# Longer rows for x, wk and wv, and a last FFN block normalised by ScalarE with the last tile in quarters

## The diff under test

In DRAM x is laid out by block and partition, wk and wv by partition, so that consecutive slices of 128 features are contiguous in a partition's row; the x tiles in SBUF get the block as an outer dimension. The loads of block 0 are cut into chunks of 1, 1, 2, 4, 4, 2, 1 and 1 slices instead of 1, 1, 1, 1, 2, 2, 2, 2, 2, 1 and 1. In the last FFN block ScalarE normalises tiles 0 to 6 whole, in two halves, and VectorE computes their shift later, after the statistics of the next tile's first half. The last tile is multiplied and added in four quarters of 512 columns; VectorE normalises its first 1280 columns and ScalarE the other 768. The diff, cut to its core:

```diff
@@ -35,11 +35,11 @@
-    xT = nc.dram_tensor("xT", [D, S], F32, kind="ExternalInput").ap()
+    xT = nc.dram_tensor("xT", [S // B, 128, DC, B], F32, kind="ExternalInput").ap()
...
-    wk = nc.dram_tensor("wk", [D, GW], F32, kind="ExternalInput").ap()
-    wv = nc.dram_tensor("wv", [D, GW], F32, kind="ExternalInput").ap()
+    wk = nc.dram_tensor("wk", [128, DC, GW], F32, kind="ExternalInput").ap()
+    wv = nc.dram_tensor("wv", [128, DC, GW], F32, kind="ExternalInput").ap()
@@ -71,8 +71,8 @@
-    xq = at("xq", [128, DC, Q], BF16, 0)
-    xo = at("xo", [128, DC, Q], BF16, 32)
+    xq = at("xq", [128, 2, DC, B], BF16, 0)
+    xo = at("xo", [128, 2, DC, B], BF16, 32)
@@ -99,7 +99,8 @@
     b1b = at("b1b", [128, D], F32, 48)
     def xs(dc, lo, n):
-        return xq[:, dc, lo:lo + n] if lo < Q else xo[:, dc, lo - Q:lo - Q + n]
+        b, lo = lo // B, lo % B
+        return (xq if b < 2 else xo)[:, b % 2, dc, lo:lo + n]
     def kr(g, kc):
         return kv[:, g, 0, kc * 128:(kc + 1) * 128]
@@ -110,7 +111,7 @@
-    CH0 = [(i, 1) for i in range(4)] + [(i, 2) for i in range(4, 14, 2)] + [(14, 1), (15, 1)]
+    CH0 = [(0, 1), (1, 1), (2, 2), (4, 4), (8, 4), (12, 2), (14, 1), (15, 1)]
@@ -133,6 +134,9 @@
+    F2_LAST = 2 * (NT * NS - 1)
+    LCUT = 1280
@@ -304,7 +308,7 @@
-            for t in range(NT):
+            for t in range(NT - 1 if ns == NS - 1 else NT):
@@ -320,6 +324,12 @@
                             mm = T.matmul(bank(4 + 2 * dh + nb), dg[c][:, t * 128:(t + 1) * 128], w1s[c][:, o:o + B],
                                           start=c == 0, stop=c == NCK - 1)
                     mm.then_inc(f2_mm, 1)
+        for qn in range(4):
+            e.wait_ge(f2_add, F2_LAST - 1 + qn // 2)
+            for c in range(NCK):
+                mm = T.matmul(bank(4 + qn), dg[c][:, Q - 128:Q], w1s[c][:, qn * B:(qn + 1) * B],
+                              start=c == 0, stop=c == NCK - 1)
+            mm.then_inc(f2_mm, 1)
 
     def act(e):
         SC = nc.scalar
@@ -391,11 +401,13 @@
                 SC.activation(dg[c].ap(), PT[c % 2].ap(), AF.Gelu,
                               bias=b0fm[:, ns * NCK + c:ns * NCK + c + 1]).then_inc(gelu, 1)
         for t in range(NT):
-            ln_rstd(NT + t)
-            e.wait_ge(ln_nm, NT + t + 1)
-            e.wait_ge(a_rstd, NT + t + 1)
-            SC.activation(r[t][:, 1024:2048], r[t][:, 1024:2048], AF.Identity, bias=nmr[:, NT + t:NT + t + 1],
-                          scale=rstd[:, NT + t:NT + t + 1]).then_inc(o_act, 1)
+            k = NT + t
+            ln_rstd(k)
+            e.wait_ge(ln_nm, k + 1)
+            e.wait_ge(a_rstd, k + 1)
+            for lo, hi in ((0, 1024), (1024, D)) if t < NT - 1 else ((LCUT, D),):
+                SC.activation(r[t][:, lo:hi], r[t][:, lo:hi], AF.Identity, bias=nmr[:, k:k + 1],
+                              scale=rstd[:, k:k + 1]).then_inc(o_act, 1)
 
     def den_ln(e, u):
         e.wait_ge(den_mm, u + 1)
@@ -484,16 +496,18 @@
         fold(NU - 1)
         normalise(NU - 1)
 
-        def stats(k, t, col):
-            for i in (col // B, col // B + 1):
-                DV.bn_stats(stt[:, t, 6 * i:6 * i + 6], r[t][:, i * B:(i + 1) * B]).then_inc(ln_st, 1)
-            if col:
-                e.wait_ge(ln_st, 2 * (NT + t + 1) if k < NT else 4 * (k + 1))
-                DV.bn_aggr(mv[:, k, :], stt[:, t, :]).then_inc(ln_mv, 1)
-                e.wait_ge(a_rstd, k + 1)
-                e.wait_ge(ln_mv, k + 1)
-                DV.scalar_tensor_tensor(nmr[:, k:k + 1], mv[:, k, 0:1], -1.0, rstd[:, k:k + 1],
-                                        ALU.mult, ALU.mult).then_inc(ln_nm, 1)
+        def stats(t, i):
+            DV.bn_stats(stt[:, t, 6 * i:6 * i + 6], r[t][:, i * B:(i + 1) * B]).then_inc(ln_st, 1)
+
+        def aggr(k):
+            e.wait_ge(ln_st, 2 * (NT + k + 1) if k < NT else 4 * (k + 1))
+            DV.bn_aggr(mv[:, k, :], stt[:, k % NT, :]).then_inc(ln_mv, 1)
+
+        def shift(k):
+            e.wait_ge(a_rstd, k + 1)
+            e.wait_ge(ln_mv, k + 1)
+            DV.scalar_tensor_tensor(nmr[:, k:k + 1], mv[:, k, 0:1], -1.0, rstd[:, k:k + 1],
+                                    ALU.mult, ALU.mult).then_inc(ln_nm, 1)
 
         for j in range(2 * NT):
             p, t = divmod(j, NT)
@@ -503,14 +517,18 @@
                 e.wait_ge(d_r[t], 16)
             DV.tensor_add(half, PT[j % 2].ap(), half).then_inc(r_add, 1)
             e.wait_ge(r_add, j + 1)
-            stats(t, t, p * 1024)
+            stats(t, 2 * p)
+            stats(t, 2 * p + 1)
             if p:
+                aggr(t)
+                shift(t)
                 if t >= 2:
                     e.wait_ge(x_tr, 2 * (t - 1))
                 DV.tensor_scalar(xbf[t % 2].ap(), r[t].ap(), mv[:, t, 0:1], rstd[:, t:t + 1],
                                  ALU.subtract, ALU.mult).then_inc(x_bf, 1)
         for ns in range(NS):
-            for t in range(NT):
+            last = ns == NS - 1
+            for t in range(NT - 1 if last else NT):
                 if ns == 0:
                     e.wait_ge(b1a, t + 1)
                 for dh in range(2):
@@ -520,12 +538,28 @@
                     if ns:
                         e.wait_ge(f2_add, i - 2 * NT + 1)
                     DV.tensor_add(half, half, PT[2 + dh].ap()).then_inc(f2_add, 1)
-                    if ns == NS - 1:
+                    if last:
                         e.wait_ge(f2_add, i + 1)
-                        stats(NT + t, t, dh * 1024)
-                if ns == NS - 1:
-                    DV.tensor_scalar(r[t][:, 0:1024], r[t][:, 0:1024], mv[:, NT + t, 0:1], rstd[:, NT + t:NT + t + 1],
-                                     ALU.subtract, ALU.mult).then_inc(o_dve, 1)
+                        stats(t, 2 * dh)
+                        stats(t, 2 * dh + 1)
+                        if t and dh == 0:
+                            shift(NT + t - 1)
+                if last:
+                    aggr(NT + t)
+        t, k = NT - 1, 2 * NT - 1
+        for qn in range(4):
+            quarter = r[t][:, qn * B:(qn + 1) * B]
+            e.wait_ge(f2_mm, F2_LAST + qn + 1)
+            e.wait_ge(f2_add, F2_LAST - 2 * NT + 2)
+            DV.tensor_add(quarter, quarter, bank(4 + qn)).then_inc(f2_add, 1)
+            e.wait_ge(f2_add, F2_LAST + qn + 1)
+            stats(t, qn)
+            if qn == 0:
+                shift(k - 1)
+        aggr(k)
+        shift(k)
+        DV.tensor_scalar(r[t][:, 0:LCUT], r[t][:, 0:LCUT], mv[:, k, 0:1], rstd[:, k:k + 1],
+                         ALU.subtract, ALU.mult).then_inc(o_dve, 1)
 
     def pool(e):
         GP = nc.gpsimd
@@ -534,14 +568,13 @@
             return src[dc * 128:(dc + n) * 128, lo:hi].rearrange("(a p) c -> p a c", p=128)
 
         for i, (dc, n) in enumerate(CH0):
-            GP.dma_start(out=xq[:, dc:dc + n, 0:B], in_=rows(xT, dc, n, 0, B)).then_inc(d_in0[i], 16)
-            GP.dma_start(out=wvs[:, dc:dc + n, :], in_=rows(wv, dc, n, 0, GW)).then_inc(d_in0[i], 16)
-            GP.dma_start(out=wks[:, dc:dc + n, :], in_=rows(wk, dc, n, 0, GW)).then_inc(d_in0[i], 16)
+            GP.dma_start(out=xq[:, 0, dc:dc + n, :], in_=xT[0, :, dc:dc + n, :]).then_inc(d_in0[i], 16)
+            GP.dma_start(out=wvs[:, dc:dc + n, :], in_=wv[:, dc:dc + n, :]).then_inc(d_in0[i], 16)
+            GP.dma_start(out=wks[:, dc:dc + n, :], in_=wk[:, dc:dc + n, :]).then_inc(d_in0[i], 16)
         for b in range(1, 4):
-            dst, lo = (xq, b * B) if b < 2 else (xo, (b - 2) * B)
             for i in range(4):
-                GP.dma_start(out=dst[:, 4 * i:4 * i + 4, lo:lo + B],
-                             in_=rows(xT, 4 * i, 4, b * B, (b + 1) * B)).then_inc(d_x[b - 1][i], 16)
+                GP.dma_start(out=(xq if b < 2 else xo)[:, b % 2, 4 * i:4 * i + 4, :],
+                             in_=xT[b, :, 4 * i:4 * i + 4, :]).then_inc(d_x[b - 1][i], 16)
         for h in range(3):
             GP.dma_start(out=wqs[h].ap(), in_=wq[h]).then_inc(d_wq[h], 16)
         for u in range(NU):
@@ -595,10 +628,15 @@
         e.wait_ge(wo_mm, 2 * NT)
         SY.dma_start(out=b1b.ap(), in_=b1f.partition_broadcast(128)).then_inc(d_b1, 16)
         for t in range(NT):
-            e.wait_ge(o_dve, t + 1)
-            SY.dma_start(out=out[t * 128:(t + 1) * 128, 0:1024], in_=r[t][:, 0:1024]).then_inc(d_out, 16)
-            e.wait_ge(o_act, t + 1)
-            SY.dma_start(out=out[t * 128:(t + 1) * 128, 1024:2048], in_=r[t][:, 1024:2048]).then_inc(d_out, 16)
+            row = out[t * 128:(t + 1) * 128, :]
+            for k in range(2):
+                if t < NT - 1:
+                    e.wait_ge(o_act, 2 * t + k + 1)
+                    lo, hi = k * 1024, (k + 1) * 1024
+                else:
+                    e.wait_ge(*((o_dve, 1) if k == 0 else (o_act, 2 * NT - 1)))
+                    lo, hi = ((0, LCUT), (LCUT, D))[k]
+                SY.dma_start(out=row[:, lo:hi], in_=r[t][:, lo:hi]).then_inc(d_out, 16)
         e.wait_ge(d_out, 16 * 2 * NT)
```

(11 more changed lines are left out.)

## What the kernel has to compute

```python
def _layernorm(x, axis=-1, eps=1e-5):
    m = jnp.mean(x, axis=axis, keepdims=True)
    v = jnp.var(x, axis=axis, keepdims=True)
    return (x - m) / jnp.sqrt(v + eps)
...
        Q = (x @ W_q).reshape(b, s, N_HEADS, HEAD_DIM).transpose(0, 2, 1, 3)
        K = (x @ W_k).reshape(b, s, N_KV_HEADS, HEAD_DIM).transpose(0, 2, 1, 3)
        V = (x @ W_v).reshape(b, s, N_KV_HEADS, HEAD_DIM).transpose(0, 2, 1, 3)
...
        scores = jnp.einsum('bhqd,bhkd->bhqk', Qr, Kr) / HEAD_DIM ** 0.5
        weights = jax.nn.softmax(scores, axis=-1)
        out = jnp.einsum('bhqk,bhkd->bhqd', weights, V_rep)
        out = out.transpose(0, 2, 1, 3).reshape(b, s, d)
        return out @ W_o
...
        D = jnp.dot(X.astype(jnp.float32), W0.T) + bias0
        D = jax.nn.gelu(D, approximate=False).astype(jnp.float16)
        E = jnp.dot(D.astype(jnp.float32), W1.T) + bias1
...
    x = _layernorm(x + _L0_attn_ref(x, L0_attn_W_q, L0_attn_W_k, L0_attn_W_v, L0_attn_W_o), axis=-1)
    x = _layernorm(x + _L0_ffn_ref(x, L0_ffn_W0, L0_ffn_bias0, L0_ffn_W1, L0_ffn_bias1), axis=-1)
```

## Where the time went without the edit

| | |
|---|---|
| time, median of 3 runs | 1506.5 us (1506.34 to 1506.56) |
| profiled execution, own time | 1505.05 us |
| its span, slowest core (all cores) | 1503.5 us (1500.1 to 1503.5) |
| granted TensorE clock, all cores | 0.995 to 0.998 |
| TensorE busy | 1464.7 us, 97% |
| VectorE, ScalarE, GpSimd busy | 585.8, 439.1, 156.3 us |
| idle before the first-stage V matmuls (line 148) | 24.3 us, 23.0 of it put down to the wk load |
| chain that ended last | PE 91%, DVE 3%, DMA 2% |

### One profiled run, no edit

The page is one execution under the profiler, slowest core; times in us unless marked ns, Lnnn a source line. Parts: engine busy times, 40 slices in busy tenths (PEclk is TensorE's granted clock), DMA queues, the critical chain, the costliest instruction groups (busy, mean ns, idle before and its releaser), DMA issues.

```text
span 1503.5 us, 18155 instructions; the slowest of 8 cores (1500.1 to 1503.5 us)
## 1 busy us (share of the span) xinstructions
PE 1464.7 (97%) x6848; PEld 663.2 (44%) x6848; DVE 585.8 (39%) x626; ACT 439.1 (29%) x507; POOL 156.3 (10%) x225
## 2 busy tenths in 40 slices
PE   5899999999999999999999999999999999999997
PEld 2344444444443445444444444444444444444443
DVE  0153898989898445113013013013013022022057
ACT  0011888888889015410110100100100100100122
POOL 8000010000001100830100100100101001001000
PEclk9999999999999999999999999999999999999999
DMA  9970354011114930760850940930930921921513
GB/s 127 173 108 12 74 76 66 15 29 29 29 32 99 223 68 1 140 112 1 133 91 1 143 82 0 154 70 1 165 59 12 169 45 21 169 35 29 84 75 149
DMA packets 42485, 116.59 MB, mean 78 GB/s; under 512 B 4128, under 2 KB 16416, under 8 KB 41248
## 3 DMA queue, kind: packets, MB, share of 16 engines
q0 software_dynamic: 38224, 96.48, 40.5%
q1 hardware_dynamic: 4176, 18.94, 3.4%
HBM read 203.49 MB, written 8.39 MB: 141 GB/s over the span
## 4 chain that ended last, share of the span: by engine, by line
PE 91%; DVE 3%; DMA 2%; POOL 1%; issue 1%; ACT 1%; DVEq 0%; ACTq 0%; POOLq 0%
PE ps L320 26%; PE ps L304 26%; PE ps L256 7%; PE ps L191 7%; PE ps L206 7%; PE ps L230 7%; PE ps L291 4%; PE ps L148 3%; PE ps L152 3%; DMA xq<-xT 2%; DVE r L522 1%; DVE stt L489 1%; PE ps L215 1%; PE ps L267 0%; POOL xq L537 0%
## 5 line engine op out<-in xcount | busy, mean ns | idle before, releaser
L320 PE MATMUL ps<-w1s,dg 128*128 128x512 bf16 x2048 | 444.3, 379 | 0.9 <-DVE r L522 0.5
L522 DVE TENSOR_TENSOR r<-r,ps 128x1024 f32<-128x1024 f32 x128 | 156.2, 1220 | 692.8 <-PE ps L320 692.8
L304 PE MATMUL ps<-x1T,w0s 128*128 128x512 bf16 x1792 | 387.9, 379 | 0.0
L320 PEld LDWEIGHTS ps<-w1s,dg 128*128 128x128 bf16 x2048 | 199.9, 98 | 243.9 <-issue 3.7
L345 ACT ACTIVATE P<-ps 128x1024 bf16<-128x1024 f32 x256 | 261.0, 1024 | 37.6 <-PE ps L206 32.1
L391 ACT ACTIVATE dg<-ps,b0fm 128x1024 bf16<-128x1024 f32 x56 | 62.3, 1113 | 711.6 <-PE ps L304 711.6
L304 PEld LDWEIGHTS ps<-x1T,w0s 128*128 128x128 bf16 x1792 | 175.3, 98 | 211.4
L206 PE MATMUL ps<-qr,kv 128*128 128x512 bf16 x512 | 152.1, 379 | 1.9 <-ACT P L345 1.7
L230 PE MATMUL ps<-P,kv 128*128 128x512 bf16 x512 | 152.3, 379 | 0.7 <-ACT P L345 0.7
L191 PE MATMUL ps<-xq,wqs 128*128 128x512 bf16 x512 | 149.8, 379 | 0.0
L206 PEld LDWEIGHTS ps<-qr,kv 128*128 128x128 bf16 x512 | 49.5, 98 | 64.1 <-issue 5.8
(11 more groups left out here) (60 smaller groups left out, 711.1 us busy)
## 6 DMA issues: line engine op xcount, KB each, us to landing
w0s<-w POOLq DMA_DIRECT2D x64, 512.0 KB, 14.2
w1s<-w POOLq DMA_DIRECT2D x64, 512.0 KB, 18.3
wqs<-wq POOLq DMA_DIRECT2D x16, 512.0 KB, 5.6
r<-xn SPq DMA_DIRECT2D x8, 1024.0 KB, 8.5
out<-r SPq DMA_DIRECT2D x16, 512.0 KB, 3.2
xo<-xT POOLq DMA_DIRECT2D x8, 512.0 KB, 57.4
woA<-wo POOLq DMA_DIRECT2D x16, 256.0 KB, 6.2
woB<-wo POOLq DMA_DIRECT2D x8, 512.0 KB, 19.8
```

The lines of the kernel that those rows point to most:

```text
L304: mm = T.matmul(bank(2 * (c % 2) + hq), w0s[c][:, dc, :], x1T[:, dc, hq * B:(hq + 1) * B], start=dc == 0, stop=dc == DC - 1)
L320: mm = T.matmul(bank(4 + 2 * dh + nb), dg[c][:, t * 128:(t + 1) * 128], w1s[c][:, o:o + B], start=c == 0, stop=c == NCK - 1)
L522: DV.tensor_add(half, half, PT[2 + dh].ap()).then_inc(f2_add, 1)
```

## On the chip

The edit hardly moved the run time (-0.42%).

The changed kernel takes 1500.27 us (1499.57 to 1500.37, five runs), beside 1506.5 us before: a ratio of 0.9958, 95% interval 0.9943 to 0.9972, 6.2 us less. All comparisons here use undisturbed runs; of the kernel with the start alone there is one such run, so its time stands without an interval.

A forecast was written before the change was run, and what follows sets the result against it. TensorE was taken to bound the kernel nearly everywhere, with gains at the two ends where it waits: start 2.5, last block 1.4 and end 2.5 sum to 6.4 us, 1506.5 - 6.4 = 1500.1 us, range 1496.0 to 1504.0.

The forecast's parts named there:

- The tile pace of the last block: Last FFN block: with VectorE's statistics, wait and normalisation share moved, TensorE sets the pace, 1.4 us less over the block.
- The way from TensorE's end to the aggregation: End: only a 512-column add and one bn_stats before the aggregation, 1.6 us instead of 3.9, 2.3 us less.
- The last normalisation and stores: End, after the aggregation: the narrower last ScalarE part gives 0.2 us more.
- The start, in size: Loads of x block 0: the last input lands earlier, 2.5 us gained after about 1 us more TensorE backlog.
- The start, in mechanism: Loads of block 0: longer rows raise 145 GB/s to an estimated 162, shrinking 44 us by about 8% to 40.5.
- The way to the other side: Start: 32 KB stride and half-clock coarse chunks delay block 0 by 7 us, giving 1509.5 us; chance of slower 0.04.

## Review

### Why the prediction was right

The kernel took 1500.27 us where 1500.1 was predicted: 6.2 us less than before, forecast 6.4. The main cause is the end: VectorE, relieved of the normalisation, no longer holds TensorE back, and less work stands between TensorE's last matmul and the last shift. With the new last FFN block alone, the start as before, the kernel took 1502.70 us beside 1506.55, 3.85 us less; with the new start alone it took 1504.06, 2.5 less. The sum holds; one of its reasons does not, one small term had the wrong sign, and that the sum came within 0.2 us is in part luck, as the misses below cancel.

- **The tile pace of the last block.** The prediction said that VectorE, with normalisation and a wait for ScalarE on it, holds TensorE to 0.222 us per matmul instead of 0.216, worth 1.4 us (its two figures give 1.5 over the 256 matmuls of the block). Right in mechanism, a little small: the adds are now 6.91 us apart per tile instead of 7.13, and they wait up to 0.78 us for TensorE instead of TensorE for them. From the start of block 1 of x to TensorE's last matmul it is 1435.2 us instead of 1437.0 (means of eight cores), 1.75 less.
- **The way from TensorE's end to the aggregation.** Predicted 3.9 us shrinking to 1.6, 2.3 us less. It is 1.97 us, 1.95 less. From the last add to the aggregation it is 1.58 us, as the sum had it; left out was that this add starts 0.39 us after TensorE's end, behind the statistics of the third quarter. With the last tile in two halves but ScalarE normalising, the aggregation starts 2.88 us after TensorE's end, the last shift came 0.9 us later than with quarters, and the kernel took 1503.9 us. So the quarters are worth 0.9 us, and the other 1.0 of the 1.95 is that VectorE no longer comes late to the last add, 1.22 us after TensorE's end before, 0.16 with the halves. From the start of block 1 to the last shift the kernel gained 3.7 us (1442.0 to 1438.3, means of eight cores); 3.7 was predicted.
- **The last normalisation and stores.** Predicted 0.2 us less from the narrower ScalarE part. This term failed: from the last shift to the end cores needed 5.1 to 5.4 us before and 5.4 to 7.3 after. Even the cores whose neighbours were over 1 us away needed 5.4 to 5.5, so the narrower part gained nothing. And the stores of two neighbouring cores that end together slow each other. After the change cores 6 and 7 made their last shift 0.2 us apart and each took 7.34 us from there, with 286 GB/s in the stores; before, the slowest core had 420 GB/s to itself. The new widths of the two stores are not the reason: with the end of before and the start as changed, two cores 0.19 us apart took 7.2 us. In the traced executions it cost the slowest core 2.0 us, against 3.3 us gained at the start of block 1 and 3.4 from there to the last shift.
- **The start, in size.** Predicted 2.5 us, measured 2.5 with the start alone (one run), and 2.4 between the whole change and the end alone (1500.27 and 1502.70 us).
- **The start, in mechanism.** The prediction read 145 GB/s for the old rows, estimated 162 for the longer ones, and took the landing of the last chunk from that rate. The rate did rise, though less: over 10 to 48 us, as means of eight cores, 159 GB/s against 155 in the trace before and 150 in two later executions with the old start. The step from the rate to the landing failed. Longer rows alone, with the old chunks of one and two slices, ran at 153 GB/s, and the last weights began at 54.8 us on the latest core, where it was 53.2 to 54.4 in three executions with the old start; the kernel took 1507.66 us, about 1 more. The new chunks alone, with the old rows, took 1504.9 us and gained 1.6, where the prediction charged them 1 us of backlog; their last weights began at 52.7 us at the latest. Only together did they bring it to 50.2 to 51.4 us. What the estimate left out is the other side of the new layout: a chunk of one or two slices is now 128 pieces at a stride of 32 KB in DRAM, where a slice of wk or wv was one contiguous piece before and one of x had a stride of 8 KB. With packets and chunks kept but every chunk contiguous in DRAM, the last weights came at 47.9 us instead of 54.8 on the latest core, and the kernel took 1501.44 us with the end of before. When the last weights began, the queue had moved 7.61 MB per core with the stride and 6.64 MB without, of which block 0 is 6.3 MB: the stride let about 1.0 MB more of later loads land first, some 6 us at 156 GB/s (an estimate), and the rate fell from 159 to 153. By these figures the change gained at the start because with its large chunks the queue is faster and fewer later loads run ahead (7.05 MB moved, where it was 7.1 to 7.2 with the old start), and it left several microseconds there.
- **The way to the other side.** The prediction named this stride, with large chunks awaited at the half clock, as what could make the kernel slower by 7 us at the start. The stride is a real cost: 6.2 us against contiguous chunks, but only about 1 us against the old layout where chunks are small; with the new chunks it did not decide. The four-slice chunk was awaited at the half clock, and that cost nothing.

The Trainium skill, "DMA: Bandwidth & Descriptors", section "Latency and other measured facts", has copies with rows of 16 KiB slow down at row pitches of 2 MiB and more, with 207 GB/s still at 512 KiB, and advises to "lay tiles out contiguously". Carried down to 32 KB, which is an estimate, its figures would make the pitch harmless. The advice agrees with these runs. The harmless pitch does not: here, with casting loads from GpSimd on all eight cores and pieces of 2 and 4 KB, 32 KB cost 6.2 us of the time (1507.66 against 1501.44), the smaller part of it by the rate, and the measurement decides.

Two things stay open. Why a stride lets later loads land ahead of earlier ones was not shown: the trace does not tell the 16 DMA engines apart, and the reading that some of them fall behind while others run ahead is an inference from the bytes. And the new end was not run with contiguous chunks, nor large chunks laid out contiguously.

### What to carry to other kernels

A load that a loop waits for chunk by chunk is judged by when its last chunk lands, not by the GB/s of the stretch; the bytes moved until then show how much of later loads ran ahead. Lay each chunk out contiguously in DRAM, in the order in which it is issued, and only then lengthen the rows. An engine that works behind TensorE and needs 7.13 us beside a 6.91 us matmul tile costs twice, per tile and once more as lateness at the end, so move work off it first and cut the last tile finer second. When all cores run the same program, the last stores of neighbours may collide; a gain that brings cores closer together can lose part of itself there.

### What the runs showed of the hardware

- Nearly equal mean rates, very different landings: 154 GB/s with the last weights at 54.8 us, 156 GB/s at 47.9 (153 and 159 as means of eight cores), with the same rows in SBUF; only the DRAM layout differed. Loads issued later had moved 1.0 MB more by then.
- Stores of neighbouring cores (0 and 1, 2 and 3, 4 and 5, 6 and 7) share something. Over the 32 pairs of the eight profiled executions, the nine with last shifts less than 0.5 us apart needed 6.5 to 7.4 us from there to the end, on both cores; the 20 that were 0.6 to 3.1 us apart needed 5.1 to 5.8; in the three that were 4.1 to 4.3 us apart the earlier core needed 5.9 to 6.8, presumably because its neighbour was then storing the tile before its last. It is the neighbour that matters: in the changed kernel cores 3 and 4, of different pairs, made their last shifts 0.1 us apart and needed 5.4 and 5.5. Times are counted on each core from its own first instruction, so that two neighbours start together is presumed. Windows of the last stores show 397 to 422 GB/s out of step and 242 to 286 in step:

```profile
1494.00:1496.00 2.00, 0.00 (x0) 0.00 (x0) 0.00 (x0) 0.00 (x0) 0.00 (x0) 0.50 1.00 286
```

```profile
1492.00:1494.00 2.00, 0.00 (x0) 0.00 (x0) 0.00 (x0) 0.00 (x0) 0.00 (x0) 0.50 0.96 397
```

  The first is core 7 of the changed kernel, whose neighbour stores with it, the second core 4 in the same execution, whose neighbour's last shift is 1.49 us later. The Trainium skill, "HBM Reference", section "Specifications (TRN2)", says that the two cores of a pair share one domain's bandwidth, a core alone well above its half and about 358 GB/s each when both stream. The direction agrees; the rates with both storing are lower here, 242 to 286 GB/s.
- In the changed kernel TensorE, idle for 6.46 us in the middle of the first stage, went on with four matmuls in 1.86 us instead of 1.02, the half clock (1.2 GHz); the granted clock of 20 to 30 us was 0.75. It cost nothing in the end, since a landing came last.
- ScalarE's first operation stood behind a table load of 1.28 us, on the path to the next block of x.
